# A decoder's top-64 attention: selection masks written as bytes on GpSimd, scores copied earlier, value products spread over the slot on TensorE

**Profiler page.** How to read it: one execution, slowest core, us unless ns; L and a number is a source line. 1 busy time by engine, 2 the same in 40 slices (tenths; PEclk the granted TensorE clock), 3 DMA queues, 4 the chain that set the end, 5 groups by cost and what they waited for, 6 DMA issues and landing times.

```text
span 1727.9 us, 22107 instructions
## 1 busy us (share of the span) xinstructions
PE 1329.4 (77%) x5229; PEld 549.9 (32%) x5296; DVE 1118.8 (65%) x5400; ACT 984.9 (57%) x1668; POOL 499.2 (29%) x149
## 2 busy tenths in 40 slices
PE   6695388788877787787788778878855679999987
PEld 2451122222222222222222222222212345555664
DVE  5636877776686776767676777677538745554635
ACT  5324576566666766676577567757611247775331
POOL 0400354344434543453345335434500000000000
PEclk9896588876797888878778878887777889999968
DMA  7014000000000000000000000000010021110001
GB/s 280 0 52 144 3 10 18 11 10 10 13 16 10 9 18 10 10 10 18 10 9 12 16 9 9 17 12 1 1 20 1 11 94 44 43 44 15 1 0 50
DMA packets 34511, 46.25 MB, mean 27 GB/s; under 512 B 5186, under 2 KB 27252, under 8 KB 33652
## 3 DMA queue, kind: packets, MB, share of 16 engines
q1 hardware_dynamic: 34420, 45.32, 7.9%
HBM read 36.39 MB, written 8.91 MB: 26 GB/s over the span
## 4 chain that ended last, share of the span: by engine, by line
PE 40%; DVE 30%; ACT 17%; issue 9%; DMA 1%; SPq 1%; POOL 0%; DVEq 0%; ACTq 0%; POOLq 0%; another core or an unknown queue 0%
DVE work L1432 5%; DVE work L1490 5%; PE wide L492 4%; DVE work L1489 4%; PE bank L797 4%; ACT w_qkvT L1030 4%; PE wide L611 4%; PE wide L609 4%; ACT sq L1036 4%; PE wide L587 3%; PE wide L485 3%; PE wide L608 3%; ACT w_qkvT L1045 3%; PE wide L568 3%; PE wide L787 2%
## 5 line engine op out<-in xcount | busy, mean ns | idle before, releaser
L1260 POOL TENSOR_SCALAR work<-work 128x1024 bf16<-128x1024 f32 x128 | 473.3, 3702 | 710.5 <-DVE work L1450 417.5
L1432 DVE MAX8 work<-work 128x8 f32<-128x64 f32 x2048 | 320.8, 220 | 8.6 <-ACT work L1023 8.6
L587 PE MATMUL wide<-w_qkvT,lowered 128*128 128x512 bf16 x256 | 117.2, 555 | 170.2 <-ACT w_qkvT L1030 170.2
L1030 ACT ACTIVATE w_qkvT<-work 128x1024 bf16<-128x1024 f32 x128 | 142.8, 1139 | 173.5 <-DVE work L1505 173.5
L568 PE MATMUL wide<-work,w_conv2T 128*128 128x512 bf16 x481 | 183.0, 465 | 74.6 <-DVE work L1450 37.7
L1023 ACT ACTIVATE work<-wide 128x1024 f32<-128x1024 f32 x128 | 130.3, 1018 | 124.1 <-PE wide L568 121.7
L1447 DVE MAX8 work<-wide 128x8 f32<-128x1024 f32 x128 | 156.8, 1225 | 0.4
L1445 DVE TENSOR_SCALAR work<-below,work 128x9 f32<-128x9 f32 x128 | 58.4, 456 | 147.0 <-ACT sq L1036 123.1
L1036 ACT ACTIVATE sq<-work 128x1024 bf16<-128x1024 f32 x128 | 145.4, 1136 | 0.0
L1045 ACT ACTIVATE w_qkvT<-work 128x1024 bf16<-128x1024 f32 x128 | 145.2, 1135 | 0.0
L609 PE MATMUL wide<-sq,ones_bf 3*128 3x512 bf16 x256 | 128.0, 500 | 7.3 <-issue 4.9
(11 more groups left out here) (290 smaller groups left out, 1997.5 us busy)
## 6 DMA issues: line engine op xcount, KB each, us to landing
work<-bk_dram SPq DMA_DIRECT2D x64, 96.0 KB
bk_dram<-work SPq DMA_DIRECT2D x8, 384.0 KB, 5.7
w_conv2T<-bq_dram SPq DMA_DIRECT2D x64, 48.0 KB
work<-dq_dram SPq DMA_DIRECT2D x64, 48.0 KB
work<-dk_dram SPq DMA_DIRECT2D x64, 48.0 KB
vB<-in_ctxV SPq DMA_DIRECT2D x1, 2176.0 KB, 8.5
ctxT<-in_ctxT SPq DMA_DIRECT2D x1, 2048.0 KB, 17.6
work<-bk_dram SPq DMA_DIRECT2D x32, 64.0 KB
```

What stands on the lines that cost most here:

```text
L587: last = nc.tensor.matmul(wide[1][:, 512 * hh:512 * hh + 512], lowered[:], b_above[:, k % 2, 512 * hh:512 * hh + 512], start=False, stop=True)
L1030: nc.scalar.activation(b_above[:, k % 2, :], b_x[:, j % 2 * 4 + k, :], ACT.Relu, bias=b_npiv[:, j % 2, k:k + 1]).then_inc(sem("b_above"), 1)
L1260: nc.gpsimd.tensor_scalar(b_unsel[:, j % 2 * 4 + k, :], b_x[:, j % 2 * 4 + k, :], b_ext[:, j % 2, k, 10:11], 0.0, ALU.subtract, ALU.min).t ...
L1432: return nc.vector.max(b_cand[:, j % 2, :, blk * TB + k], runs[:, :, blk, :])
```

**Old kernel.**

| | before |
|---|---|
| median of 3 runs | 1732.31 us (1723.84 to 1733.89) |
| profiled execution, its own time | 1730.13 us |
| span of the profile | 1727.9 us |
| granted TensorE clock, mean | 0.821 |
| PE busy | 1329.4 us (77%) |
| DVE busy | 1118.8 us (65%) |
| ACT busy | 984.9 us (57%) |
| POOL busy | 499.2 us (29%) |

**Computes.**

```python
scores = jnp.einsum('bhqa,bhka->bhqk', q, k) * SCALE
soft = jax.nn.softmax(scores, axis=-1)
vals, idx = jax.lax.top_k(soft, K_TOP)                       # K_TOP = 64
hard = jnp.zeros_like(soft).at[b_i, h_i, q_i, idx].set(vals)
w = hard / (hard.sum(axis=-1, keepdims=True) + 1e-09)
e = jnp.einsum('bhqv,bhva->bhqa', w, v)
```

**Patch.**

- `b_excess` on ACT is gone. POOL writes that mask (`b_above_of`), and it writes both masks as bytes: each is the upper byte of a bfloat16 whose lower byte was zeroed once. The difference to the threshold times 2**100 becomes 0 or 255 in that byte, so the mask's value is 0 or a huge negative number; PE adds it through one matrix, half the identity, where it had +2**126 and -2**126 times the identity. POOL's operations are subtract or add, then multiply, where it had subtract, then min.
- PE computes the next head's scores, and the value products of two key tiles, in each of the rounds k = 1, 2, 3 and the rest after them, where both came after all four rounds. ACT copies the scores in the same places.
- The copies of the values (`b_vh`) and of the log move from DVE to POOL.
- The final check also flags thresholds of tiny magnitude.

```diff
--- before.py
+++ after.py
@@ -54,6 +54,7 @@
 BF16 = mybir.dt.bfloat16
 F16 = mybir.dt.float16
 U32 = mybir.dt.uint32
+U8 = mybir.dt.uint8
 ALU = mybir.AluOpType
 ACT = mybir.ActivationFunctionType
 AX = mybir.AxisListType
@@ -63,7 +64,8 @@
 ROUND = 12582912.0
 MARK = -3.0e38
 MASKED = -1.0e30
-HUGE = 2.0 ** 126
+STEEP = 2.0 ** 100
+FLAT = 2.0 ** -60
 
 
 def decoder(nc, t):
@@ -93,8 +95,7 @@
         ident_bf = sb("ident_bf", [P, P], BF16)
         ones = sb("ones", [P, P])
         ones_bf = sb("ones_bf", [P, P], BF16)
-        raised = sb("raised", [P, P], BF16)
-        lowered = sb("lowered", [P, P], BF16)
+        halved = sb("halved", [P, P], BF16)
         blockmask = sb("blockmask", [P, P])
         headmask = sb("headmask", [P, HC])
         causal = sb("causal", [P, S])
@@ -186,6 +187,8 @@
         b_unsel = b.take(8, SC, dt=BF16)
         b_above = (w["qkvT"][:].rearrange("p a d -> p (a d)")[:, 0:SC].bitcast(BF16)
                    .rearrange("p (a n) -> p a n", a=2))
+        above_top = b_above.bitcast(U8).rearrange("p a (n c) -> p a n c", c=2)[:, :, :, 1]
+        unsel_top = b_unsel.bitcast(U8).rearrange("p a (n c) -> p a n c", c=2)[:, :, :, 1]
         b_dead = (sq[:, 0, :].bitcast(BF16),
                   w["qkvT"][:].rearrange("p a d -> p (a d)")[:, SC:SC + SC // 2].bitcast(BF16))
         b_shiftT = sq[:, 1, :].bitcast(BF16).rearrange("p (a n) -> p a n", a=2)
@@ -584,7 +587,7 @@
                     b_products(wide[1], j, k, hh, more=True)
                 pe.wait_ge(sem("b_above"), i * 16 + (4 * j + k + 1))
                 for hh in range(2):
-                    last = nc.tensor.matmul(wide[1][:, 512 * hh:512 * hh + 512], lowered[:],
+                    last = nc.tensor.matmul(wide[1][:, 512 * hh:512 * hh + 512], halved[:],
                                             b_above[:, k % 2, 512 * hh:512 * hh + 512], start=False, stop=True)
                 last.then_inc(sem("b_below"), 1)
 
@@ -601,7 +604,7 @@
 
                 n = 8 * j + kt
                 if kt == 0:
-                    pe.wait_ge(sem("b_unsel"), i * 16 + (4 * j + 4))
+                    pe.wait_ge(sem("b_unsel"), i * 20 + (5 * j + 4))
                     pe.wait_ge(sem("b_shiftT"), i * 4 + (j + 1))
                 wait(pe, "b_probs", i * 32 + (n - 1))
                 ps = half(2, kt % 2)
@@ -609,7 +612,7 @@
                 nc.tensor.matmul(ps, ones_bf[0:3, :], b_shiftT[0:3, j % 2, :], start=False, stop=False)
                 for k in range(TB):
                     last = nc.tensor.matmul(ps[:, k * P:(k + 1) * P], b_unsel[:, j % 2 * 4 + k, kt * P:(kt + 1) * P],
-                                            raised[:], start=False, stop=(k == TB - 1))
+                                            halved[:], start=False, stop=(k == TB - 1))
                 last.then_inc(sem("b_turned"), 1)
 
             def b_attend(i, j, kt):
@@ -637,21 +640,25 @@
                 one, two, three, nxt = back(i, j, 1), back(i, j, 2), back(i, j, 3), ahead(i, j)
                 one, two = one if picked else None, two if turned else None
                 for k in range(TB):
-                    if three and k == 2:
+                    if three and k == 1:
                         b_back(*three)
                     if one:
                         b_below(*one, k)
                     if two:
                         for kt in (2 * k, 2 * k + 1):
                             b_turn(*two, kt)
+                    if more and k >= 1:
+                        b_scores(*nxt, k - 1)
+                    if two and k >= 1:
+                        for kt in (2 * k - 2, 2 * k - 1):
+                            b_attend(*two, kt)
                 if one:
                     b_shifts(*one)
-                for k in range(TB):
-                    if more:
-                        b_scores(*nxt, k)
-                    if two:
-                        for kt in (2 * k, 2 * k + 1):
-                            b_attend(*two, kt)
+                if more:
+                    b_scores(*nxt, 3)
+                if two:
+                    for kt in range(CTB - 2, CTB):
+                        b_attend(*two, kt)
 
             for k in range(TB):
                 b_scores(0, 0, k)
@@ -1019,19 +1026,14 @@
             def b_copy(i, j, k):
 
                 act.wait_ge(sem("b_scores"), i * 16 + (4 * j + k + 1))
-                wait(act, "b_unsel", i * 16 + (4 * (j - 2) + k + 1))
+                wait(act, "b_unsel", i * 20 + (5 * (j - 2) + k + 1))
+                wait(act, "b_total", i * 16 + (4 * (j - 2) + k + 1))
                 nc.scalar.activation(b_x[:, j % 2 * 4 + k, :], wide[0][:], ACT.Copy).then_inc(sem("b_s_copied"), 1)
 
-            def b_excess(i, j, k):
+            def b_sign(i, j, k):
 
                 if k == 0:
                     act.wait_ge(sem("b_pivot"), i * 4 + (j + 1))
-                wait(act, "b_below", i * 16 + (4 * j + k - 1))
-                nc.scalar.activation(b_above[:, k % 2, :], b_x[:, j % 2 * 4 + k, :], ACT.Relu,
-                                     bias=b_npiv[:, j % 2, k:k + 1]).then_inc(sem("b_above"), 1)
-
-            def b_sign(i, j, k):
-
                 wait(act, "b_signs", i * 16 + (4 * j + k))
                 nc.scalar.activation(b_dead[0], b_x[:, j % 2 * 4 + k, :], ACT.Sign, bias=b_npiv[:, j % 2, k:k + 1],
                                      accum_out=b_ext[:, j % 2, k, 9:10]).then_inc(sem("b_signs"), 1)
@@ -1070,24 +1072,22 @@
                 one, two = one if picked else None, two if turned else None
                 for k in range(TB):
                     if one:
-                        if k == 0:
-                            b_excess(*one, 0)
-                        if k < 3:
-                            b_excess(*one, k + 1)
                         b_sign(*one, k)
-                        if k >= 1:
-                            b_total(*one, k - 1)
-                    if three and k == 1:
+                    if three and k == 0:
                         b_out_row(*three)
                     if two:
-                        for kt in (2 * k, 2 * k + 1):
-                            b_weights(*two, kt)
+                        b_weights(*two, 2 * k)
+                    if one and k >= 1:
+                        b_total(*one, k - 1)
+                    if two:
+                        b_weights(*two, 2 * k + 1)
+                    if more and k >= 1:
+                        b_copy(*nxt, k - 1)
                 if one:
+                    b_total(*one, 3)
                     b_shift_row(*one)
-                    b_total(*one, 3)
                 if more:
-                    for k in range(TB):
-                        b_copy(*nxt, k)
+                    b_copy(*nxt, 3)
 
             for k in range(TB):
                 b_copy(0, 0, k)
@@ -1252,24 +1252,50 @@
                 pool.wait_ge(sem("pool_step"), 2 * n + 2)
                 nc.gpsimd.tensor_scalar(w_raw[n], w_raw[n], -ROUND, 1.0, ALU.add, ALU.mult).then_inc(sem("w_whole"), 1)
 
-            def b_unsel_of(i, j, k):
-
+            def b_above_of(head, k):
+
+                j = head % 4
                 if k == 0:
-                    wait(pool, "b_turned", i * 32 + 8 * (j - 1))
-                pool.wait_ge(sem("b_least"), i * 16 + (4 * j + k + 1))
-                nc.gpsimd.tensor_scalar(b_unsel[:, j % 2 * 4 + k, :], b_x[:, j % 2 * 4 + k, :], b_ext[:, j % 2, k, 10:11],
-                                        0.0, ALU.subtract, ALU.min).then_inc(sem("b_unsel"), 1)
-
-            def b_slot(i, j):
-
-                for k in range(TB):
-                    b_unsel_of(i, j, k)
+                    pool.wait_ge(sem("b_pivot"), head + 1)
+                wait(pool, "b_below", 4 * head + k - 1)
+                nc.gpsimd.tensor_scalar(above_top[:, k % 2, :], b_x[:, j % 2 * 4 + k, :], b_npiv[:, j % 2, k:k + 1],
+                                        STEEP, ALU.add, ALU.mult).then_inc(sem("b_above"), 1)
+
+            def b_unsel_of(head, k):
+
+                j = head % 4
+                if k == 0:
+                    wait(pool, "b_turned", 8 * (head - 1))
+                pool.wait_ge(sem("b_least"), 4 * head + k + 1)
+                nc.gpsimd.tensor_scalar(unsel_top[:, j % 2 * 4 + k, :], b_x[:, j % 2 * 4 + k, :], b_ext[:, j % 2, k, 10:11],
+                                        -STEEP, ALU.subtract, ALU.mult).then_inc(sem("b_unsel"), 1)
+
+            def b_values(head):
+
+                wait(pool, "b_oT_ps", head - 1)
+                nc.gpsimd.tensor_copy(b_vh[:, head % 2, :], vB[:, head * (CTB * V1):(head + 1) * (CTB * V1)]
+                                      ).then_inc(sem("b_vh"), 1)
+
+            def b_logged(head):
+
+                pool.wait_ge(sem("b_least"), 4 * head + 4)
+                nc.gpsimd.tensor_copy(b_log[:, head * LOG:(head + 1) * LOG],
+                                      b_ext[:, head % 2].rearrange("p k n -> p (k n)")).then_inc(sem("b_unsel"), 1)
 
             for n in range(4):
```

(36 more changed lines are left out.)

**Estimate beforehand.** The prediction took each slot's serial mask rounds and DVE sorting, 32.4 us, as the bound. Terms 3.1 + 0.4 + 0.4 - 2.7 = 1.2 us per slot, 38 us over 32 heads, gave 1694 us, range 1635 to 1795.

**Outcome.** The edit cost 1.6% of the run time.

The changed kernel takes 1756.88 us (median of 4, 1753.9 to 1759.12) against 1730.17 us before: a ratio of 1.0158 (95% interval 1.013 to 1.0186), 27 us slower. 1694 us was forecast, with faster as the likeliest case.

A forecast was written before the change was run, and what follows sets the result against it.

The forecast's parts named there:

- two small copies: Top-64 attention slot: DVE loses two copies of about 0.2 us each, a gain of 0.4 us per slot.
- shorter POOL passes: Mask passes on POOL: being shorter, they disturb DVE less, a gain of 0.4 us per slot.
- PE's added work: Before the last mask round: scores and four value products, 4.7 us, about 2 us in PE's waits; cost 2.7 us.
- The copy wait goes: End of the four mask rounds: copies run inside the rounds, so DVE's 3.07 us wait per slot should go.
- mostly after: PE's restart behind the sorting: half clock first, with the added products coming mostly after that; a pair takes 1.89 us.
- ACT's masks are off the path except the first: Mask rounds: ACT loses four masks of 1.14 us, of which only the first lies on the path.
- POOL's passes take 1.05 us each: Eight mask passes on POOL, add/subtract and multiply, byte output too: 1.05 us each, 8.4 us per slot.
- The other side: Ways to a slower kernel: slow byte passes, about 1840 us, or low clock, near 1780 us; slower given 0.30.
- the milder way: PE's clock stays low while the added products run, doubling them; ends near 1780 us; no chance of its own.
- the strongest: POOL's byte passes take 3.70 us, 29.6 us per slot; slot about 36 us, time about 1840 us; no own chance.
- Half clock after the sorting: PE still idles during DVE's sorting half, so it restarts at half clock (granted 1.00 through the idle, then 0.52).

**Why the prediction was wrong.**

The main cause of the 27 us is the place of the value products on PE. PE's part of a selection round ends with the mask product, which adds the round's mask to the scores. The changed kernel puts a pair of key tiles of value products, 1.89 us at full clock and up to 3.55 us at half clock, ahead of the mask products of the third and the fourth round, and PE works them in that order: a mask that was ready at 610.09 us waited until 611.07 us for its product. The same products are then missing while DVE sorts, so that PE stands idle longer and starts the rounds at half clock. With the value products alone put back behind the four rounds, the kernel took 1670.6 us instead of 1756.9 us: 86 us less, and 3.2% less than before the change (ratio 0.9683). The rest of the change is a gain of about 60 us, which the value products more than took back.

The step that failed is another one. The prediction added up, for a slot, a gain of 3.1 us for DVE's wait for the score copies, gains of 0.4 us for two small copies and 0.4 us for shorter POOL passes, and a cost of 2.7 us for PE's added work. Measured by kernels that put in one part after the other, the cost of the value products is 2.7 us a slot (86 us over 32 heads), and the masks and small copies gain 1.3 us (40 us) in place of 0.8 us. But the early scores and copies, the part that removes the wait, gain 0.6 us (19 us) and not 3.1 us. A wait was taken as pure gain.

Point by point:

- *The copy wait goes (gain 3.07 us a slot).* This is the step that failed. The wait, which is for the first of the four copies, went: DVE starts sorting right after the last pick. But it is not a gain of 3.1 us. Early scores and copies, with the back transposes a round earlier, take the kernel from 1689.9 us (new masks, old order; four runs from 1686.3 to 1697.8 us) to 1670.6 us (value products late; 1667.0 to 1682.7 us): 19 us, or 0.6 us a slot. The four rounds with their waits fall by 1.4 us a slot and the sorting grows by 0.6 us. DVE's wait for the copies was 37.3 us in 14 slots and is gone, but its wait for ACT's signs goes from 22.9 us in 14 slots to 48.2 us in 15. A part of the wait was only moved into the rounds. Each early copy of 1.02 us now stands in ACT's order among the signs that the rounds need; that this is the reason is argued and not tested.
- *PE's added work costs 2.7 us a slot (4.7 us of products, 2 us of them in PE's waits).* The size is near, though the value products alone reach it: they lengthen the rounds by 3.05 us (19.75 to 22.80 us) and cost 2.7 us a slot, with no scores in these numbers. It is made up otherwise than forecast, so the match is in part luck. Against the kernel with the value products late, PE's stretch between the second and the third mask product, averaged over 32 heads, is 2.8 us longer (7.44 against 4.64 us). The first pair stands there and takes 2.54 us on average, where the sum had 1.89 us, as if the products came "mostly after" the half clock. The stretch between the third and the fourth, with the second pair at full clock, is not longer at all (4.92 against 4.97 us). And the stretch between the first and the second, which has no value product, is 1.2 us longer (6.46 against 5.30 us), because PE now always enters it at half clock; the sum had nothing for that.
- *The order as a whole.* These two terms made a gain of 0.4 us a slot, 12 us. With the new order alone, and the masks as they were, the kernel took 1763.5 us, 34 us more than before; on the new masks the same order cost 67 us.
- *ACT's masks are off the path except the first.* Wrong, in the other direction. The masks moved to POOL alone, in the old order, gained 40 us where 26 us was forecast (both with the two small copies), and the waits point to ACT's order, where a mask stood ahead of a sign: DVE's wait for the signs fell from 48.3 to 22.9 us in 14 slots. In the new order only 7 us of this gain show (1763.5 to 1756.9 us); in the changed kernel DVE waits longer for PE's mask products (68.4 us) than for ACT's signs (41.6 us).
- *POOL's passes take 1.05 us each.* Right for the four with add (1.12 us), wrong for the four with subtract (3.71 us). It cost little: with all eight made with add, in a kernel that leaves part of the selection out, it was 1750.0 us instead of 1756.9 us.
- *The other side.* What came was named in part, as the milder way (low clock while all the added products run, 1780 us): the first pair ran partly at half clock, by slot, and the second pair at full clock. The one named as the strongest, slow passes for both masks, is real and does not happen here: with subtract in the first mask as well the kernel took 1880.2 us.
- *Half clock after the sorting.* It was forecast, and the idle time even grew, from 5.3 to 8.5 us a slot, because PE has less left to do during the sorting: with the value products late it was 3.6 us. Twenty-four extra products in that gap, whose results are thrown away, made the kernel 25 us faster (1731.9 us). The Trainium skill ("TensorE: Matmul & The Clock Gate", section "HAM oscillation — how this bites in real kernels") says that a loop whose PE waits on every pass can start each pass with a cold clock; the trace agrees: 1.03 us for two products of 512 columns behind each gap, 0.59 us later in the slot.

What stays open: how much of the 86 us is half clock and how much the length of the work. The kernel with the extra products shows at least 25 us for the clock. The stretch from the first mask product to the second, 1.2 us longer over 32 heads without a value product in it, gives an estimate of 37 us for the clock there, if all of it reached the total. More extra products were not tried.

**What to carry to other kernels.**

When rounds depend on one another through several engines, an in-order engine's filler work belongs behind the rounds, or in gaps that are longer than the filler at the clock of that moment. A wait that vanishes is worth what the stretch around it gets shorter, so measure the stretch and not the wait. When a change has several parts, time each alone: here the parts (masks and small copies to POOL, scores and copies early, value products between the rounds), put in one after the other, were worth -40, -19 and +86 us, and their sum, +27 us, hid two good ones. In another sequence they are worth something else: the masks put in last gain 7 us.

**What the runs showed of the hardware.**

On POOL, the pass over 128 x 1024 float32 elements took 1.12 us as add then multiply and 3.71 us as subtract then multiply, with the same byte output and an operand of one value a row in both. Swapping add and subtract moved a pass from one figure to the other in both directions. The array that holds the operand changed with the operation each time, and no run separates the two. The old pass, subtract then min with bfloat16 output, took 3.70 us. The Trainium skill ("GPSIMD Engine Reference", section "3.1 Elementwise — side-by-side cycle accounting") gives about 1.03 cycles an element for bodies of up to two operations; at its 1.2 GHz an estimate from that page is 0.88 us for 1024 elements. The add pass with 1.12 us comes near it, the subtract pass does not, and the measurement decides.

The byte output with a stride of two bytes cost little: 1.12 us against 1.04 us for an add and multiply by constants with a packed bfloat16 output of the same length.

Behind the same idle time the granted clock differed. With twenty-four extra products of 512 columns ahead of it PE stood idle for 2.95 to 2.97 us in each of 27 slots in the middle of the stage; the first mask product behind that gap ran at full clock in 21 of them (0.60 us), and the second, 5.1 to 6.6 us later, at half clock in all 27 (1.06 us).
